# Cross-attention's key mask as a 97th operand row, with 1/sqrt(32) put into wq, in a three-layer fp32 decoder

### Which function is being tuned?

```python
q = _linear(q_in, wq, bq).reshape(B, Sq, NUM_HEADS, D_K).transpose(0, 2, 1, 3)
k = _linear(kv_in, wk, bk).reshape(B, Sk, NUM_HEADS, D_K).transpose(0, 2, 1, 3)
v = _linear(kv_in, wv, bv).reshape(B, Sk, NUM_HEADS, D_K).transpose(0, 2, 1, 3)
scores = jnp.einsum('bhqd,bhkd->bhqk', q, k) / jnp.sqrt(jnp.asarray(D_K, q.dtype))
scores = jnp.where(mask == 0, jnp.asarray(-1000000000.0, scores.dtype), scores)
attn = jax.nn.softmax(scores, axis=-1)
out = jnp.einsum('bhqk,bhkd->bhqd', attn, v)
```

### What does the change do?

Cross-attention's mask no longer goes through VectorE's pass over the scores. The pack tile gets a 97th partition: on the query side it holds ones (put there once by two DMAs from a tile that GpSimd fills), on the key side 0 or -1e30 for each key, converted on one partition and copied by one small DMA for each of the four items. The matmul contracts over 97 rows, and the maxima are one `tensor_reduce` over 128x512 in place of two `tensor_tensor_reduce` over 128x256. The factor 1/sqrt(32), which the fused pass applied, goes into the two wq pieces of CA (ScalarE rewrites each staged piece in place, ahead of the high part) and into the q bias. Self-attention is left as it was.

```diff
@@ sync engine
+            def load_mask_row(i):
+                row = slice(MASK_ROW, MASK_ROW + 1)
+                src = mask_raw[row, ITEMS[i][2], :].bitcast(F32).unsqueeze(1).to_broadcast([1, 8, S])
+                sp.dma_start(pack_view(i)[row, 1, :, :].bitcast(F32), src).then_inc(s_mask_row[i % 2], 16)
...
+                elif e[:2] == ("mask", CA):
+                    sp.wait_ge(s_one, 1)
+                    wait_from(sp, s_scores, G0[CA0 - 4])
+                    one_row = ones[MASK_ROW:MASK_ROW + 1, :].unsqueeze(1).to_broadcast([1, 8 * S // P, P])
+                    for n in range(2):
+                        into = pack[MASK_ROW:MASK_ROW + 1, n, 0:8 * S].bitcast(F32)
+                        sp.dma_start(into.rearrange("p (m t) -> p m t", t=P), one_row).then_inc(s_one_row, 16)
+                    sp.wait_ge(s_mask, B + 1)
+                    load_mask_row(CA0)
+                    load_mask_row(CA0 + 1)
...
                     wait_from(sp, s_scores, G0[i - 1] if i >= 2 else 0)
+                    if i >= CA0 + 2:
+                        load_mask_row(i)
@@ TensorE, scores
+                rows = MASK_ROW + 1 if layer == CA else MASK_ROW
+                if j == 0 and layer == CA:
+                    pe.wait_ge(s_one_row, 32)
+                    pe.wait_ge(s_mask_row[i % 2], 16 * (1 + (i - CA0) // 2))
...
-                    mm = pe.matmul(into, pk[0:96, 0, slot, t * P:(t + 1) * P], pk[0:96, 1, slot, :],
+                    mm = pe.matmul(into, pk[0:rows, 0, slot, t * P:(t + 1) * P], pk[0:rows, 1, slot, :],
                                    start=True, stop=True)
@@ ScalarE, staged pieces and exponentials
+                    if name in SCALED:
+                        act.activation(raw[:, :], raw[:, :], ACT.Copy, scale=SCORE_SCALE).then_inc(s_scaled, 1)
+                        act.wait_ge(s_scaled, SCALED.index(name) + 1)
                     ins = act.activation(hi[:, rest], raw[:, rest], ACT.Copy)
...
-                                   scale=rstd[:, b, t:t + 1] if layer == L0 else -1.0,
+                                   scale=rstd[:, b, t:t + 1] if layer == L0 else -1.0 if layer == SA else 1.0,
@@ VectorE
+                if b == 0:
+                    q_bias = cols_sb[:, COL_BIAS[(CA, "q")]:COL_BIAS[(CA, "q")] + KC]
+                    dve.tensor_scalar(q_bias, q_bias, SCORE_SCALE, None, ALU.mult).then_inc(s_bias, 1)
...
+            def convert_mask_row():
+                dve.wait_ge(s_m, 16 * (B + 1))
+                row = mask_raw[MASK_ROW:MASK_ROW + 1, 0:B, :]
+                dve.tensor_scalar(row.bitcast(F32R), row, 0.0, MASKED, ALU.is_equal, ALU.mult).then_inc(s_mask, 1)
...
+                if layer == CA:
+                    dve.tensor_reduce(neg_max[:, hb, :], two(bank), AX.X, ALU.max, negate=True).then_inc(s_max, 1)
+                    return
                 for t in range(TB):
...
-                                                   scale=-float(HEAD[layer]) ** -0.5, scalar=3e38, op0=ALU.add,
+                                                   scale=-SCORE_SCALE, scalar=3e38, op0=ALU.add,
@@ the plan: the mask's place
-s56
+s56 mask.ca0
...
-s63 *k7 a58 e62 e63 mask.ca0 wo10.0 a59 t60 +wo6 e64
+s63 *k7 a58 e62 e63 wo10.0 a59 t60 +wo6 e64
...
-s79 t76 rep13 wo12.0 +w2.0 a75 wo12.1 mask.ca1 e78 e79
+s79 t76 rep13 wo12.0 +w2.0 a75 wo12.1 e78 e79
```

More of the change, by code:

```diff
@@ L29 @@
 MASKED = -1e30
+SCORE_SCALE = 32.0 ** -0.5
 RSQRT_SEED = float(0x5F3759DF)
@@ L250 @@
 DVE_LO = {entry(token)[1] for token in PLAN.split() if token[0] == "*"}
+SCALED = [("q", 6), ("q", 7)]
+MASK_ROW = 96
+CA0 = [layer for layer, _, _ in ITEMS].index(CA)
 LN_LAST = 5
@@ L354, in decoder @@
         mask_add = sb("mask_add", [P, TB, S])
+        ones = sb("ones", [P, P])
         rows_sb = sb("rows_sb", [P, 2, 3, D])
@@ L434, in decoder @@
         s_mask = sem("s_mask")
+        s_mask_row = [sem(f"s_mask_row{n}") for n in range(2)]
+        s_one = sem("s_one")
+        s_one_row = sem("s_one_row")
+        s_bias = sem("s_bias")
+        s_scaled = sem("s_scaled")
         s_sumsq = sem("s_sumsq")
@@ L590, in load_piece, with load_mask @@
                 sp.dma_start(place, src).then_inc(loaded, 16)
-            def load_mask(layer, b):
-                if layer == SA:
+            def load_mask(b):
+                if b < B:
                     sp.dma_start(mask_raw[:, :, :], mask_qk[b, 0].rearrange("(t p) k -> p t k", p=P)).then_inc(s_m, 16)
                 else:
-                    sp.dma_start(mask_raw[:, 0, :], mask_k[b, 0, 0].partition_broadcast(P)).then_inc(s_m, 16)
+                    sp.dma_start(mask_raw[MASK_ROW:MASK_ROW + 1, 0:B, :], mask_k[:, 0, 0].unsqueeze(0)).then_inc(s_m, 16)
+            def load_mask_row(i):
+                row = slice(MASK_ROW, MASK_ROW + 1)
+                src = mask_raw[row, ITEMS[i][2], :].bitcast(F32).unsqueeze(1).to_broadcast([1, 8, S])
+                sp.dma_start(pack_view(i)[row, 1, :, :].bitcast(F32), src).then_inc(s_mask_row[i % 2], 16)
             def load_rows(n):
@@ L610, in _ @@
                     load_piece(int(load[1:]))
-            masks = [(SA, 0), (SA, 1), (CA, 0), (CA, 1)]
             done = 0
@@ L624, in _ @@
                     sp.wait_ge(s_sumsq, B)
[L625 to L628, removed]
+                    load_mask(0)
+                elif e[:2] == ("mask", SA):
+                    sp.wait_ge(s_mask, e[2] + 1)
+                    load_mask(e[2] + 1)
+                elif e[:2] == ("mask", CA):
[8 more added lines that the diff above has]
+                    load_mask_row(CA0 + 1)
                 elif e[0] == "job" and e[2] == 1 and e[1][0] in "qk":
@@ L922, in job @@
                     layer = ITEMS[i][0]
+                    if layer == CA:
+                        act.wait_ge(s_bias, 1)
                     if layer == L0:
@@ L946, in job @@
                         act.wait_ge(s_scores, G0[NI - 1])
-                        act.wait_ge(s_mask, 2 * B)
+                        for n in range(2):
+                            act.wait_ge(s_mask_row[n], 16 * B)
                         if m:
@@ L1071, in _ @@
             pool.wait_ge(s_ident, 1)
+            pool.memset(ones[:, :], 1.0).then_inc(s_one, 1)
             pool.affine_select(out=ident[:, :].bitcast(F32R), in_=ident[:, :], compare_op=ALU.not_equal, fill=1.0,
@@ L1193, in sum_squares, with convert_mask @@
                 ins.then_inc(s_sumsq, 1)
[L1195 to L1200, removed]
-                                  ALU.mult).then_inc(s_mask, 1)
-                dve.wait_ge(s_mask, n + 1)
+            def convert_mask(b):
+                dve.wait_ge(s_m, 16 * (b + 1))
+                if b == 0:
+                    q_bias = cols_sb[:, COL_BIAS[(CA, "q")]:COL_BIAS[(CA, "q")] + KC]
+                    dve.tensor_scalar(q_bias, q_bias, SCORE_SCALE, None, ALU.mult).then_inc(s_bias, 1)
+                wait_from(dve, s_max, G0[8 + 2 * b])
+                dve.tensor_scalar(mask_add[:, :, :], mask_raw[:, :, :], 0.0, MASKED, ALU.is_equal,
+                                  ALU.mult).then_inc(s_mask, 1)
+                dve.wait_ge(s_mask, b + 1)
+            def convert_mask_row():
+                dve.wait_ge(s_m, 16 * (B + 1))
+                row = mask_raw[MASK_ROW:MASK_ROW + 1, 0:B, :]
+                dve.tensor_scalar(row.bitcast(F32R), row, 0.0, MASKED, ALU.is_equal, ALU.mult).then_inc(s_mask, 1)
             def maxima(g):
@@ L1216, in maxima @@
                 dve.wait_ge(s_scores, g + 1)
+                if layer == CA:
+                    dve.tensor_reduce(neg_max[:, hb, :], two(bank), AX.X, ALU.max, negate=True).then_inc(s_max, 1)
+                    return
                 for t in range(TB):
                     part = bank[:, t * S:(t + 1) * S]
-                    ins = dve.tensor_tensor_reduce(out=part, in0=part, in1=mask_add[:, t if layer == SA else 0, :],
-                                                   scale=-float(HEAD[layer]) ** -0.5, scalar=3e38, op0=ALU.add,
+                    ins = dve.tensor_tensor_reduce(out=part, in0=part, in1=mask_add[:, t, :],
+                                                   scale=-SCORE_SCALE, scalar=3e38, op0=ALU.add,
                                                    op1=ALU.min, accum_out=neg_max[:, hb, t:t + 1])
@@ L1354, in _ @@
                     unit_output(e[1])
-                elif e[0] == "mask":
-                    convert_mask(e[1], e[2])
+                elif e[:2] == ("mask", SA):
+                    convert_mask(e[2])
+                elif e[:2] == ("mask", CA):
+                    convert_mask_row()
                 elif e[0] == "sumsq":
```

### What did one profiled run look like?

One profiled execution on the slowest core, in us unless ns is written; L12 is line 12 of the kernel. 1 busy time (PEld: TensorE's weight loads), 2 busy tenths in 40 slices (PEclk: granted clock), 3 DMA queues, 4 the chain that ended last, 5 costly groups with the idle time before them and its releaser, 6 DMA issues.

```text
span 432.6 us, 9127 instructions; the slowest of 8 cores (430.4 to 432.6 us)
## 1 busy us (share of the span) xinstructions
PE 420.7 (97%) x3190; PEld 394.9 (91%) x3190; DVE 331.3 (77%) x776; ACT 303.0 (70%) x778; POOL 124.2 (29%) x165
## 2 busy tenths in 40 slices
PE   8999999999999999999999999999999999999994
PEld 8899999999998999999999999889889889899893
DVE  2798877787978888888999799989998665545036
ACT  3689686579675688798878886989799754232240
POOL 0236222003010435044071075314472422505000
PEclk9999999999999999999999999999999999999999
DMA  7935321340411076516560639046570641000001
GB/s 205 317 113 170 123 98 50 111 152 8 148 48 51 11 185 190 130 48 155 179 170 0 148 100 253 3 118 176 120 215 34 196 145 50 0 2 2 0 34 64
DMA packets 18173, 46.75 MB, mean 108 GB/s; under 512 B 2768, under 2 KB 3792, under 8 KB 18128
## 3 DMA queue, kind: packets, MB, share of 16 engines
q1 hardware_dynamic: 18128, 46.17, 36.9%
HBM read 32.53 MB, written 1.05 MB: 78 GB/s over the span
## 4 chain that ended last, share of the span: by engine, by line
PE 80%; DVE 10%; DMA 4%; issue 2%; SPq 2%; ACT 2%; DVEq 0%; ACTq 0%
PE job L286 47%; PE out L838 8%; PE probsT L821 7%; PE scores L286 5%; PE probsT L286 5%; PE scores L789 3%; PE scores L811 2%; DMA rows_sb<-in_acts 2%; PE job L664 2%; DVE scores L1220 2%; DVE pT_lo L1233 2%; DMA pack<-nat 2%; SPq L647 1%; DVE nat L1165 1%; ACT probs L974 1%
## 5 line engine op out<-in xcount | busy, mean ns | idle before, releaser
L286 PE MATMUL job<-region,ring 128*128 128x256 f32 x960 | 125.8, 285 | 1.1 <-DVE region L1044 0.9
L286 PEld LDWEIGHTS job<-region,ring 128*128 128x128 f32 x960 | 118.6, 191 | 2.4 <-DVE region L1044 1.1
L1054 POOL TENSOR_TENSOR ring<-stage,ring 128x1024 fp32r<-128x1024 f32 x25 | 60.2, 2419 | 69.5 <-ACT ring L910 69.4
L1233 DVE TENSOR_TENSOR pT_lo<-probsT,pT_hi 128x512 fp32r<-128x512 f32 x96 | 64.8, 682 | 8.4 <-ACT pT_hi L982 7.6
L982 ACT ACTIVATE pT_hi<-probsT 128x512 fp32r<-128x512 f32 x96 | 56.7, 600 | 16.3 <-PE probsT L821 8.3
L974 ACT ACTIVATE probs<-scores,neg_max 128x256 f32<-128x256 f32 x128 | 59.4, 475 | 6.3 <-DVE neg_max L1220 4.4
L821 PE MATMUL probsT<-ident,probs 128*128 128x128 f32 x384 | 56.3, 273 | 0.0
L1092 POOL COPY inv_rep<-inv_sum 128x512 f32<-128x512 f32 x16 | 12.8, 797 | 137.9 <-DVE inv_sum L1229 117.9
L1220 DVE CUSTOM_DVE_ANT_0 scores<-scores,mask_add 128x256 f32<-128x256 f32 x128 | 51.4, 441 | 0.1
L286 PE MATMUL job<-ring,region 128*128 128x256 f32 x384 | 51.2, 285 | 0.0
L286 PEld LDWEIGHTS job<-ring,region 128*128 128x128 f32 x384 | 47.7, 191 | 0.6 <-DVE nat L1165 0.2
(11 more groups left out here) (148 smaller groups left out, 738.8 us busy)
## 6 DMA issues: line engine op xcount, KB each, us to landing
stage<-in_w SPq DMA_DIRECT2D x47, 512.0 KB, 3.9
pack<-nat SPq DMA_DIRECT2D x96, 128.0 KB, 2.4
rows_sb<-in_rows SPq DMA_DIRECT2D x3, 768.0 KB, 7.0
stage<-in_acts SPq DMA_DIRECT2D x4, 512.0 KB, 4.8
rows_sb<-in_acts SPq DMA_DIRECT2D x2, 512.0 KB, 11.6
x<-in_x SPq DMA_DIRECT2D x2, 512.0 KB, 12.2
out<-x SPq DMA_DIRECT2D x3, 256.0 KB, 2.0
rows_sb<-in_w SPq DMA_DIRECT2D x1, 512.0 KB, 10.5
```

The costliest lines, as they stand in the source:

```text
L286: mm = pe.matmul(out, lhs[a], rhs[b], start=first and n == 0, stop=last and n == 2)
L1054: ins = eng.tensor_tensor(lo[:, rest], raw[:, rest], hi[:, rest], ALU.subtract)
L1233: dve.tensor_tensor(pT[1][:, g % 2, :, :], two(probsT_ps[g % 2]), pT[0][:, g % 2, :, :], ALU.subtract).then_inc(s_pT_lo, 1)
```

### What were the times without the change?

| | |
|---|---|
| time, median of 3 runs | 452.34 us (433.67 to 453.03) |
| the profiled execution's own time | 434.39 us |
| its span, slowest core | 432.6 us |
| TensorE matmul busy | 420.7 us (97%) |
| VectorE busy | 331.3 us (77%) |
| ScalarE busy | 303.0 us (70%) |
| GpSimd busy | 124.2 us (29%) |
| chain that ended last | PE 80%, DVE 10%, DMA 4%, issue 2%, SPq 2%, ACT 2% |

### What was expected?

The prediction took TensorE to set cross-attention's pace, with VectorE close behind. It summed -2.5 us for the maxima, +0.5 for ScalarE's passes and +0.3 for DMA issues to -1.7 us on 433.67 to 434.39: 432 us, range 427 to 451.

### What happened to the run time?

New time over old: 1.0067, so slower.

| | before | after |
|---|---|---|
| time, median | 452.34 us (433.67 to 453.03) | 455.42 us (437.1 to 455.94) |
| undisturbed executions | 433.67, 434.19 us | 437.1, 437.28 us |
| the profiled execution's span, slowest core | 432.6 us | 435.0 us |
| VectorE busy | 331.3 us | 328.0 us |
| TensorE matmul busy | 420.7 us | 421.4 us |

The change made the kernel slower by a small amount: after over before is 1.0067, 95% interval 1.0051 to 1.0083, some 2.9 us. In the three other executions of after two cores each ran TensorE at a mean granted clock of 0.93 and needed 452.2 to 453.8 us, which sets its median; the ratio compares executions without this, and the four in the table's second row alone give 1.0075, inside the interval.

A forecast was written before the change was run, and what follows sets the result against it.

The forecast's parts named there:

- the passes in place: ScalarE's two extra passes of 1,059 ns over wq pieces, where it is busy 29.52 of 35 us: charged +0.5 us.
- the gain: Cross-attention, about 260 to 330 us: less VectorE work on the maxima, credited -2.5 us.
- the mask row's DMAs: Last two items: one DMA issue more per item ahead of its packs; +0.3 us, the 97th row included.
- 15.2 us less: VectorE in cross-attention: 32 heads' mask-and-minimum passes and accumulator reads, 37.1 us, against one reduction each, 21.9 us.
- half a microsecond hidden behind modelled matmul ends: Part of the -2.5 us in cross-attention, beside 2 us of TensorE's 2.8 us idle time.
- The 97th row: Cross-attention's score matmuls: contracting over the 97th row leaves them as they are.
- within 2%: Whole kernel: time within 2% of before, chance 0.89; faster by over 2% 0.06, slower by over 2% 0.05.
- The strongest way to end slower: Converted-mask wait and ScalarE's passes delay weight pieces and packs; tuned order loses its slack, some 5 us, 439 us.

### Why was the prediction wrong?

Forecast were 432 us, a gain of 1.7 us, with a range of 427 to 451 us; the measured median was 455.42 us (452.34 us before), and the ratio of the times 1.0067, a loss of some 2.9 us. The forecast started from the fastest times of the kernel before, 433.67 to 434.39 us, and the upper end of the range, said to take in the spread up to 453.03 us, lay under that kernel's median: an unchanged median would have missed the range too. The sum itself failed in all three of its terms, each time to the same side: the passes in place cost 1.9 us and not 0.5, the gain was 0.4 us and not 2.5, the mask row's DMAs cost 1.2 us and not 0.3. Together that turns -1.7 us into +2.7 us.

**The main cause of the slowdown is the two passes in place on ScalarE.** (They put the factor 1/sqrt(32) into the staged wq pieces.) Added alone to the old kernel they made it 1.0042 times as long (1.0025 to 1.0058) and put TensorE 1.9 us behind by 239 us, the whole lag that the changed kernel has there; over the stretch from 201 to 349 us the changed kernel loses 2.6 us. The prediction charged 0.5 us for them, since ScalarE was busy only 29.52 of 35 us in the window from 200 to 235 us. That step failed. A window's mean idle time is not slack at the place where the work is put: ScalarE takes its work in a fixed order, the pass stood right in front of an exponential that the next transposes needed, and there ScalarE had no gap to give: behind the first pass the exponential came 1.1 us later. Each pass of 1.07 us cost TensorE about 0.55 us at once (0.59 and 0.52 us). Another 0.68 us came by way of GpSimd, as the timelines have it: its addition of the residual row came later and met VectorE's scaling of x, which took 2.53 us in place of 1.41 with the passes alone (1.89 us in the changed kernel).

**The gain of the new maxima was mis-sized.** The prediction took 37.1 us of VectorE work against 21.9 us, 15.2 us less, and credited 2.5 us of it: 2 of the 2.8 us for which TensorE was idle in cross-attention, and half a microsecond hidden behind modelled matmul ends. With the passes, the conversion and the mask row's two late DMAs left out, the rest of the change put TensorE ahead by 0.43 us, and the kernel took 0.9996 times the old time (0.9980 to 1.0012). Two steps failed here. First, TensorE's idle time was taken for time that it waited for the maxima. In the trace of before (core 4) the waits there ended with the packs' DMA (0.7 us), the scaling of x (0.7 us), low parts of probabilities (0.5 us) and exponentials (0.5 us), which wait for the maxima, but none with the maxima themselves; and from the 1,901st to the 2,701st matmul, 239 to 349 us, TensorE's idle time fell from 2.70 to 2.56 us only. Second, the sum of durations was wrong because instructions of VectorE overlap in the records. The old maxima of one head, before, core 4:

```profile
281.85 0.42 DVE L1220 CUSTOM_DVE_ANT_0 scores<-scores,mask_add 128x256 f32<-128x256 f32 x1
282.19 0.14 DVE L1220 DVE_READ_ACCUMULATOR2_ANT neg_max<- 128x1 f32 x1
282.19 0.46 DVE L1220 CUSTOM_DVE_ANT_0 scores<-scores,mask_add 128x256 f32<-128x256 f32 x1
282.57 0.14 DVE L1220 DVE_READ_ACCUMULATOR2_ANT neg_max<- 128x1 f32 x1
282.57 0.68 DVE L1153 TENSOR_TENSOR o_sum<-job,o_sum 128x512 f32<-128x512 f32 x1
```

and the new maxima, after:

```profile
283.38 0.68 DVE L1265 TENSOR_REDUCE neg_max<-scores 128x2 f32<-128x512 f32 x1
283.97 0.68 DVE L1193 TENSOR_TENSOR o_sum<-job,o_sum 128x512 f32<-128x512 f32 x1
```

From the start of a head's maxima to the start of the instruction behind them the old form takes 0.72 us and the new one 0.59 us (medians over all cores and all cross-attention heads whose next instruction follows at once: 0.722 and 0.598 us). So a head saves 0.12 us of VectorE and not 0.47, and 32 heads some 4 us. VectorE's busy time agrees: it fell from 331.3 to 327.2 us with this rest of the change alone, and to 328.0 us with the whole of it. The Trainium skill, in "Perfetto Trace Analysis", section "DVE / Act Engine Instruction", says that the reported time of such an instruction runs until the write is acknowledged, and that the next one may begin to fetch before that; the trace agrees, with a start 0.34 us after that of an instruction of 0.42 us.

**The mask row's DMAs were under-priced.** The prediction charged 0.3 us for one more issue ahead of the packs in the last two items. Taking these two DMAs away brought 1.1 us back by 349 us (a lag of 1.52 in place of 2.63 us), and with the passes and the conversion left out they cost 1.2 us (a lag of 0.79 us with these DMAs, -0.43 us without). The issue of 0.7 us lies straight on the path from VectorE's last low part over the packs to the first scores of the item.

**What held.** The 97th row leaves the matmul as it is, 306 ns against 304 ns over 96 rows, and the ratio stayed within 2%, to which the prediction gave a chance of 0.89. The strongest way to end slower, as the prediction put it, was that the sync engine's wait for the converted mask and ScalarE's passes hold back weight pieces and packs, for some 5 us. The passes and late packs were real, and came to 3.1 us together (1.9 and 1.2), less 0.4 of gain: 2.7 us, against 2.63 in the changed kernel's trace. The way was another: what the passes held back was exponentials, and a weight piece's low part on GpSimd; the packs were late by the mask row's own issue; and without the conversion the lag by 239 us stayed, 1.85 against 1.90 us.

**What repairing one part would have done.** Leaving out the passes alone made the kernel 1.0092 times as long as the old one, slower than the whole change: the conversion of the mask row on VectorE then met GpSimd's addition, took 2.57 us in place of 0.42, and put TensorE 3.2 us behind. With the passes and the conversion both left out, no lag was left before the mask row's two late DMAs, at 288 us.

### What carries over to other kernels?

Where TensorE follows a written order with no idle time, price added work on a helper engine at the instruction that stands right behind it and what that one feeds, not by the engine's mean idle share in a window; and follow what it delays on the other engines as well. Credit a saving against TensorE's idle time only where a listed wait ends with the instruction that is made shorter. Count the cost of short VectorE instructions from start to next start; the sum of their durations promised 15 us here where 4 were to be had. A DMA of a few kilobytes costs its issue, 0.7 us here, if it is put in front of the transfers that the next matmul waits for.

### What did the runs show of the hardware?

A VectorE instruction on one partition can stand still for the whole of a GpSimd instruction. The conversion of 1x512 words took 0.42 to 0.44 us ahead of a GpSimd addition of 128x1024, and 2.55 to 2.58 us when it began 0.11 to 0.13 us behind the start of that addition, on all eight cores. The pair of scalings of x with a second tensor operand went from 1.41 us to 2.53 us when it met more of the same addition. Not every instruction is held: in the kernel before, VectorE's passes over the scores in PSUM, which read the mask as a second tensor, ran beside that addition at their usual 0.46 us. The Trainium skill, in "SBUF — State Buffer", section "SBUF: two separate sides", says that VectorE and GpSimd share a pair of ports as an exclusive lock, held for a whole instruction, which a VectorE instruction takes when it reads two SBUF tensors, against a GpSimd instruction that reads SBUF, or runs in a two-port mode. The trace agrees with the lock: the conversion ended 0.29 us after the addition's end, and the passes that were not held read one of their two tensors from PSUM. In which mode the conversion ran, with its single tensor operand, no run here shows.
